# Split operands for the up layers of the last mixture of experts, with their weights split during attention

**Profiler page.** How to read it: one execution, slowest core, us unless ns; L and a number is a source line. 1 busy time by engine, 2 the same in 40 slices (tenths; PEclk the granted TensorE clock), 3 DMA queues, 4 the chain that set the end, 5 groups by cost and what they waited for, 6 DMA issues and landing times. The chain is left out here.

```text
span 2957.0 us, 35009 instructions
## 1 busy us (share of the span) xinstructions
PE 2598.5 (88%) x13324; PEld 1403.6 (47%) x13324; DVE 786.1 (27%) x1774; ACT 1493.3 (50%) x2164; POOL 470.8 (16%) x497
## 2 busy tenths in 40 slices
PE   6878399985867775999999999999969999999999
PEld 3657288873445553222222222222224656556655
DVE  3445322225636663210120121021110211112111
ACT  1222022212324453999999999999952222232221
POOL 0133400007623441100100010010001000000000
PEclk8989699997878886999999999999979999999999
DMA  5922266642101225200210120010030000000000
GB/s 211 421 92 73 101 249 234 233 165 75 40 22 63 73 88 136 67 19 10 69 31 16 33 61 19 10 39 18 8 115 17 22 22 22 0 22 22 15 8 8
DMA packets 102451, 217.97 MB, mean 74 GB/s; under 512 B 16748, under 2 KB 54892, under 8 KB 99708
## 3 DMA queue, kind: packets, MB, share of 16 engines
q1 hardware_dynamic: 96140, 198.95, 20.0%
q0 software_dynamic: 6144, 16.79, 1.8%
HBM read 126.02 MB, written 89.72 MB: 73 GB/s over the span
## 5 line engine op out<-in xcount | busy, mean ns | idle before, releaser
L1614 ACT ACTIVATE sm_prob<-sm_s 128x1024 f32<-128x1024 f32 (+3 forms) x1152 | 985.3, 1135 | 43.0 <-PE sm_s L1576 37.4
L1592 PE MATMUL sm_o<-sm_prob,s_vx 128*17 128x512 f32 (+3 forms) x4608 | 569.2, 566 | 15.3 <-POOL sm_prob L1556 8.2
L1576 PE MATMUL sm_s<-sm_qst,sm_kst 50*128 50x512 f32 (+3 forms) x2304 | 493.2, 468 | 36.2 <-DMA sm_qst<-shT 24.5
L1576 PEld LDWEIGHTS sm_s<-sm_qst,sm_kst 50*128 50x128 f32 x2304 | 208.8, 185 | 588.6 <-ACT sm_prob L1614 523.0
L1556 POOL TENSOR_SCALAR_AFFINE_SELECT sm_prob<-sm_prob 128x512 f32<-128x512 f32 x128 | 82.0, 640 | 903.2 <-ACT sm_prob L1614 903.2
L1627 DVE COPY sm_o_sb<-sm_o 128x512 f32<-128x512 f32 x32 | 22.1, 692 | 608.6 <-PE sm_o L1592 607.5
L1631 DVE RECIPROCAL sm_o_n<-sm_den 128x512 f32<-128x512 f32 x32 | 107.3, 3353 | 277.4 <-DMA sm_den<-den 277.4
L1930 DVE SCALAR_TENSOR_TENSOR s_xres<-f_dn,f_we,s_xres 128x192 f32<-128x192 f32 x128 | 47.5, 414 | 494.1 <-PE f_dn L1793 494.1
L1592 PEld LDWEIGHTS sm_o<-sm_prob,s_vx 128*17 128x17 f32 x4608 | 76.5, 95 | 163.3 <-issue 128.2
L696 PE MATMUL ex_u<-ex_xT,ex_w 128*128 128x256 f32 x624 | 142.9, 383 | 0.0
L735 ACT ACTIVATE ex_hid<-ex_u,ex_w 128x256 f32<-128x256 f32 x78 | 32.7, 470 | 216.8 <-PE ex_u L696 216.8
(11 more groups left out here) (285 smaller groups left out, 3156.0 us busy)
## 6 DMA issues: line engine op xcount, KB each, us to landing
xs<-l_zeros SPq DMA_DIRECT2D x16, 2176.0 KB, 49.5
ex_w<-w2s SPq DMA_DIRECT2D x39, 640.0 KB, 5.8
ex_w<-in_w SPq DMA_DIRECT2D x39, 514.0 KB, 3.7
ex_xt<-xs SPq DMA_DIRECT2D x39, 256.0 KB, 2.7
xs<-ex_y SPq DMA_DIRECT2D x39, 256.0 KB, 2.4
kT<-pq_turned SPq DMA_DIRECT2D x8, 1024.0 KB, 4.4
qT<-pq_turned SPq DMA_DIRECT2D x8, 1024.0 KB, 4.1
sm_kst<-kT SPq DMA_DIRECT2D x64, 128.0 KB, 3.1
```

The lines of the kernel that those rows point to most:

```text
L1576: last = nc.tensor.matmul(ps_s[m % PAIRS][:, a, q0:], kst[64 * a:64 * a + 50, g % 2, pair, kc * CH + j * P:kc * CH + (j + 1) * P], qst[64 ...
L1592: last = nc.tensor.matmul(ps_o[u % 2][32 * h:32 * h + VW, q0:], vx[:, kc, j, (g * GH + h) * VW:(g * GH + h + 1) * VW], prob[:, n % RING, h ...
L1614: nc.scalar.activation(prob[:, n % RING, 2 * pair:2 * pair + 2, q0:], ps_s[(2 * n + pair) % PAIRS][:, :, q0:], ACT.Exp).then_inc(exp_done, 1)
```

**Old kernel.**

| | before |
|---|---|
| time, median of 3 runs | 2959.95 us |
| time of the profiled execution | 2958.73 us |
| its span in the trace | 2957.0 us |
| last stage (first projection's load to the end) | 2196.6 to 2957.0 us |
| TensorE busy, whole span | 2598.5 us (88%) |
| ScalarE busy, whole span | 1493.3 us (50%) |
| VectorE busy, whole span | 786.1 us (27%) |
| exponentials of the attention stage, L1614 on ScalarE | 985.3 us |
| TensorE's granted clock, mean | 0.935 |

**Task.**

```python
# last sublayer, x: 4096 x 256 (float32)
scores = q @ k.T / 4; causal softmax per head (16 heads of 16)
ao = (softmax(scores) @ v) @ wo.T;  ao[:, :64] = 0;  x = x + ao
xf = rms(x) * n2_w
probs = softmax(xf @ gate_w.T);  the two best of 4 experts, renormalized -> wts
o0 = gelu(xf @ e0_up.T) @ e0_down.T
o1 = (silu(xf @ e1_w1.T) * (xf @ e1_w2.T)) @ e1_down.T
o2 = gelu(gelu(gelu(xf @ e2_l1.T) @ e2_l2.T) @ e2_l3.T) @ e2_l4.T
o3 = gelu(gelu(xf @ e3_down.T) @ e3_up.T) @ e3_out.T
moe = wts[:, 0] * o0 + wts[:, 1] * o1 + wts[:, 2] * o2 + wts[:, 3] * o3;  moe[:, :64] = 0
out = x + gate * moe       # hidden widths are 512, e3_down gives 256
```

**Change tried.** Each operand of an up layer becomes two float32r parts, a rounded one (hi) and the rest (lo), and each product becomes three matmuls: hi by hi, lo weight by hi input, hi weight by lo input. In `ffn1` VectorE splits the normalized input and the hidden layers that feed another up layer, two operations for each 128x512 block. The weights are split in `softmax`, one piece of 128x512 in each of the first 19 units; 4 pieces (`e2_l1`, `e0_up`) stay in SBUF, the other 15 go to DRAM and are loaded at the start of `ffn1`, with a signal for each layer. Small inputs of `ffn1` are loaded during `softmax`. The buffers of plain hidden layers are fewer, `oT` has one buffer in place of two, and `junk` and the waits of `target_free` are gone.

```diff
+UPS = ("e2_l1", "e0_up", "e2_l2", "e3_down", "e2_l3", "e3_up", "e1_w1", "e1_w2")
...
+PIECE = 512
+PIECES = sum(SIZE.values()) // PIECE                       # 19
+HELD = (SIZE["e2_l1"] + SIZE["e0_up"]) // PIECE            # 4
+REST = UPS[2:]
 # top_two
     nc.vector.tensor_tensor(b["log"][:], lg, wide(b["mx"][:]), ALU.subtract).then_inc(shifted, 1)
+    meanwhile()
     v.wait_ge(exp_done, c + 1)
 # softmax, queue
+                def store_piece(i):
+                    sp.wait_ge(w_lo, i + 1)
+                    if i >= HELD:
+                        sp.dma_start(d["wparts"][:, :, i * PIECE:(i + 1) * PIECE], wst[:].bitcast(F32)).then_inc(w_stored, 16)
+                    if i + 1 < PIECES:
+                        sp.dma_start(wraw[:], d["ups"][:, (i + 1) * PIECE:(i + 2) * PIECE]).then_inc(raw_loaded, 16)
...
+                for name, src in (("wo2", "wo2"), ("wg1", "wg1"), ("nw", "nw"), ("iota1", "iota")):
+                    sp.dma_start(s[name][:], d[src]).then_inc(late_loaded, 16)
+                sp.dma_start(wraw[:], d["ups"][:, 0:PIECE]).then_inc(raw_loaded, 16)
                 for u in range(UNITS):
...
                         sp.dma_start(d["oT"][rows, c * CH:(c + 1) * CH], o_n[32 * h:32 * h + HD, :]).then_inc(o_stored, 16)
+                    if u < PIECES:
+                        store_piece(u)
 # softmax, vector
                     nc.vector.tensor_tensor(o_n[:], o_n[:], o_sb[:], ALU.mult).then_inc(on_ready, 1)
+                    if u < PIECES:
+                        v.wait_ge(raw_loaded, 16 * u + 16)
+                        if u > HELD:
+                            v.wait_ge(w_stored, 16 * (u - HELD))
+                        hi, lo = (s["wheld"][:, i, u * PIECE:(u + 1) * PIECE] if u < HELD else wst[:, i] for i in range(2))
+                        nc.vector.tensor_copy(hi, wraw[:]).then_inc(w_hi, 1)
+                        v.wait_ge(w_hi, u + 1)
+                        nc.vector.tensor_tensor(lo, wraw[:], hi.bitcast(F32), ALU.subtract).then_inc(w_lo, 1)
 # ffn1, queue
+                sp.dma_start(oT[:], oT_d[0]).then_inc(oT_loaded, 16)
                 sp.dma_start(x3[:], x3_d[0]).then_inc(x3_loaded, 16)
-                for dst, src in large:
-                    sp.dma_start(dst[:], src).then_inc(loaded, 16)
+                load_weights("e2_l2")
+                sp.dma_start(downs[:], d["downs"]).then_inc(downs_loaded, 16)
+                for name in REST[1:]:
+                    load_weights(name)
 # ffn1, tensor
                 def up(c, st):
                     name, kt, outs, src, _, dst = st
-                    if src != "hT":
-                        pe.wait_ge(*read_by(c, last_writer[src]))
+                    if c == 0 and name in REST:
+                        pe.wait_ge(w_loaded[name], 16)
...
                         for k in range(kt):
-                            last = nc.tensor.matmul(up_ps[u % 4][:], w[name][:, k, j * P:(j + 1) * P], buf[src][:, k, :],
-                                                    start=k == 0, stop=k == kt - 1)
+                            if j == 0:
+                                pe.wait_ge(lo_ready[src], c * kt + k + 1)
+                            nc.tensor.matmul(up_ps[u % 4][:], weight(name, 0, k, j), parts[src][:, 0, k, :], start=k == 0, stop=False)
+                            nc.tensor.matmul(up_ps[u % 4][:], weight(name, 1, k, j), parts[src][:, 0, k, :], start=False, stop=False)
+                            last = nc.tensor.matmul(up_ps[u % 4][:], weight(name, 0, k, j), parts[src][:, 1, k, :], start=False, stop=k == kt - 1)
 # ffn1, tensor: the wait for loads and scaled down weights moves from the first up layer to the first down layer
-                    if c == 0:
-                        pe.wait_ge(loaded, 16 * len(large))
-                        pe.wait_ge(const_set, 3)
 # ffn1, vector
+                def split(to, k, src):
+                    nc.vector.tensor_copy(parts[to][:, 0, k, :], src).then_inc(hi_ready, 1)
+                    v.wait_ge(hi_ready, splits.up())
+                    nc.vector.tensor_tensor(parts[to][:, 1, k, :], src, parts[to][:, 0, k, :].bitcast(F32), ALU.subtract).then_inc(lo_ready[to], 1)
...
                 turn(0)
+                split_rows(0)
...
-                        if st[0] == "e1_w2":
+                        if st[0] in ("e2_l2", "e3_down"):
+                            split_hidden(c, st)
+                        elif st[0] == "e1_w2":
...
                                 turn(c + 1)
+                                split_rows(c + 1)
```

More of the change, by code:

```diff
@@ L49 @@
 W2ROW = H0 // P * D + D
+UPS = ("e2_l1", "e0_up", "e2_l2", "e3_down", "e2_l3", "e3_up", "e1_w1", "e1_w2")
+DOWNS = ("e0_down", "e1_down", "e2_l4", "e3_out")
+WIDE = dict(zip(UPS, (H1, H1, H1, D, H1, H1, H1, H1)))
+SIZE = dict(zip(UPS, (KH * H1, KH * H1, H1 // P * H1, KH * D, H1 // P * H1, KH * H1, KH * H1, KH * H1)))
+START = {n: sum(SIZE[m] for m in UPS[:i]) for i, n in enumerate(UPS)}
+PIECE = 512
+PIECES = sum(SIZE.values()) // PIECE
+HELD = (SIZE["e2_l1"] + SIZE["e0_up"]) // PIECE
+REST = UPS[2:]
 class Tally:
@@ L755, in experts_pass, with top_two @@
     release(nc, handles)
-def top_two(nc, v, lg, b, tiles, experts, eps, dve_seq, seq, shifted, exp_done, c, ready):
+def top_two(nc, v, lg, b, tiles, experts, eps, dve_seq, seq, shifted, exp_done, c, ready, meanwhile):
     wide = lambda ap: ap.unsqueeze(2).to_broadcast([P, tiles, experts])
@@ L1485, in softmax @@
         den = sb("den", [P, CH])
-        (zero_set, ones_set, s_done, exp_done, masked, pv_done, o_read, den_stored, den_spread, rec_ready, on_ready, o_stored) = (sem(x) for x in
-            ("zero_set", "ones_set", "s_done", "exp_done", "masked", "pv_done", "o_read", "den_stored", "den_spread", "rec_ready", "on_ready", "o_stored"))
+        wraw = sb("wraw", [P, PIECE])
+        wst = sb("wst", [P, 2, PIECE], F32R)
+        (zero_set, ones_set, s_done, exp_done, masked, pv_done, o_read, den_stored, den_spread, rec_ready, on_ready, o_stored,
+         raw_loaded, w_hi, w_lo, w_stored, late_loaded) = (sem(x) for x in
+            ("zero_set", "ones_set", "s_done", "exp_done", "masked", "pv_done", "o_read", "den_stored", "den_spread", "rec_ready", "on_ready", "o_stored",
+             "raw_loaded", "w_hi", "w_lo", "w_stored", "late_loaded"))
         k_loaded = [sem(f"k_loaded{c}") for c in range(NC)]
@@ L1545, in _ @@
                         sp.dma_start(d["oT"][rows, c * CH:(c + 1) * CH], o_n[32 * h:32 * h + HD, :]).then_inc(o_stored, 16)
+                    if u < PIECES:
+                        store_piece(u)
                 sp.wait_ge(o_stored, 64 * UNITS)
+                sp.wait_ge(w_stored, 16 * (PIECES - HELD))
+                sp.wait_ge(late_loaded, 64)
             @block.gpsimd
@@ L1642, in ffn1 @@
     stages = [("e2_l1", KH, HT, "hT", "gelu", "ha"), ("e0_up", KH, HT, "hT", "gelu", "hb"),
-              ("e2_l2", HT, HT, "ha", "gelu", "hc"), ("down", 0, "hb"),
-              ("e3_down", KH, KH, "hT", "gelu", "hz"), ("e2_l3", HT, HT, "hc", "gelu", "ha"),
-              ("e3_up", KH, HT, "hz", "gelu", "hb"), ("e1_w1", KH, HT, "hT", "silu", "hs"), ("down", 2, "ha"),
+              ("e2_l2", HT, HT, "l1", "gelu", "ha"), ("down", 0, "hb"),
+              ("e3_down", KH, KH, "hT", "gelu", "hc"), ("e2_l3", HT, HT, "l2", "gelu", "ha"),
+              ("e3_up", KH, HT, "z", "gelu", "hb"), ("e1_w1", KH, HT, "hT", "silu", "hc"), ("down", 2, "ha"),
               ("e1_w2", KH, HT, "hT", "times", "hc"), ("down", 3, "hb"), ("down", 1, "hc")]
+    split_of = {"e2_l1": "l1", "e2_l2": "l2", "e3_down": "z"}
     jobs, of_stage = [], {}
@@ L1662, in ffn1 @@
         tp = [ctx.enter_context(nc.psum_tensor(f"f1_tp{i}", [P, CH], F32)) for i in range(2)]
-        w = {n: sb("w_" + n, list(d["m_" + n].shape)) for n in UPS}
+        wrest = sb("wrest", [P, 2, (PIECES - HELD) * PIECE], F32R)
         downs = sb("downs", [P, E1, HT, KEEP])
-        wg = sb("wg", [P, KH, E1])
-        nw = sb("nw", [P, 2, KH])
-        iota = sb("iota", [P, E0])
+        wo, wg, nw, iota = s["wo2"], s["wg1"], s["nw"], s["iota1"]
         halfneg = sb("halfneg", [P, TILES])
         ssq, rms, mx, z = (sb(n, [P, TILES]) for n in ("ssq", "rms", "mx", "z"))
-        junk = sb("junk", [P, TILES, D])
         xh = sb("xh", [P, TILES, D])
         x3 = sb("x3", [P, TILES, D])
[L1673 to L1677, removed]
+        oT = sb("oT", [P, KH, CH])
+        hT = sb("hT", [P, KH, CH])
+        plain = {n: sb(n, [P, HT, CH]) for n in ("ha", "hb", "hc")}
+        pT = sb("pT", [P, 2, KH, CH], F32R)
+        pA, pB = (sb(n, [P, 2, HT, CH], F32R) for n in ("pA", "pB"))
+        parts = dict(hT=pT, l1=pA, l2=pB, z=pA)
         lgs, notnan, log, pr = (sb(n, [P, TILES, E1]) for n in ("lgs", "notnan", "log", "pr"))
@@ L1685, in ffn1, with weight @@
         we = sb("we", [P, TILES, E1])
-        (small_loaded, loaded, const_set, x3_loaded, x3_used, base_ready, ssq_ready, rms_ready, xhat_ready, trans_done, hT_act, hT_dve,
```

(99 more changed lines are left out.)

**Effect.** The kernel now needs 3.2% less time.

The kernel with the change takes 2865.78 us (median of 4 runs, 2862.23 to 2867.36) beside 2960.15 us before (median of 4): a ratio of 0.9682, 95% interval 0.9666 to 0.9699, so 94 us less. The forecast was 2826 us with a range of 2800 to 2872: the direction and the mechanism held, the gain is 94 us where 134 were foreseen. The profiled execution has a span of 2865.6 us.

The account below looks back on a forecast made before the run. TensorE's matmuls were taken to pace the last stage, ScalarE's exponentials the attention stage. 2960 less 134 (up layers) and 10 (stage start), plus 5 (gaps) and 5 (attention), gave 2826 us, range 2800 to 2872.

Parts of the forecast that it names:

- 0.213 us for a float32r matmul of 512 columns: Last stage, up layers: one cycle a column at full clock, 228 matmuls in 48.6 us a chunk, 134 us saved over eight.
- 5 us allowed for gaps: Last stage: 5 us added in all for gaps from the twelve VectorE splits a chunk.
- a bound of 0.26 us: Up layers: most a float32r matmul pair could take at full clock; at that price only about 48 us would be saved.
- Ten us at the start of the stage: Last stage's start: held first layers, waits per load and earlier small loads remove TensorE's 8.07 us wait; 10 us off.
- the split at two to three us: Start of the last stage: the first split of an input was to cost two to three us.
- The splits in the steady chunks: Last stage: twelve splits a chunk, about 18 us on a mostly idle VectorE, each covered by another layer or down layers.
- The splits of the weights during attention: Attention stage, paced by ScalarE's exponentials: nineteen weight splits fit mostly in the slack of VectorE and the queue; 5 us added.
- The strongest other side: Up layers: float32r on 128 rows keeps 0.43 us, 262 us more, about 3220 us; chance of slower overall 0.06.

**Why the prediction was right, and where it was off.**

**What made the kernel faster.** Two passes of plain float32 per product became three float32r matmuls: a chunk has 228 matmuls of 0.234 us in place of 152 passes of 0.430 us, and fell from 91.30 to 79.22 us, 96.6 us over the eight chunks, against 94 us measured on the whole. With plain products put back, and the rest of the change kept, the kernel took 2963.2 us, the time of before (ratio 1.0013, interval 1.0000 to 1.0026). So the number and the pace of TensorE's passes are the cause. The rest of the change comes out near nothing in that run: the last stage was 3.0 us shorter than before, the time from the last attention score to that stage's first load 2.2 us shorter, and the attention stage 4.9 us longer.

**The step that was mis-sized: 0.213 us for a float32r matmul of 512 columns.** The forecast took 134 us from 228 x 0.213 = 48.6 us a chunk. It had read the price from scores at half the granted clock (six matmuls, three pairs side by side, in 1.54 us, so 0.51 us a pair with the start-up), took one cycle a column from that, and scaled it to the full clock. Both clocks can be seen in the trace after: in the first chunk, at a granted clock of 0.50, float32r matmuls follow each other every 0.427 us, 512 cycles of 1.2 GHz; at full clock they follow every 0.234 us, where 512 cycles of 2.4 GHz are 0.213. That is 0.021 us for each of 1824 matmuls, 38 us, nearly the 40 us between 2826 and 2866 us. That this one term fits the whole difference is in part luck: the start of the stage gave some 6 us less than was forecast, and 5 us allowed for gaps were not needed. Cutting each matmul in two halves left the time nearly as it was (2868.7 us), so it is no cost of a matmul or of its weight load; bfloat16 parts in the same program gave 0.216 us a matmul and 2830.2 us, so it goes with float32r columns; what in them costs the time stays open. The forecast named a bound of 0.26 us from the same rows, and the truth lay between the bound and the likeliest case. The Trainium skill, "TensorE: Matmul & The Clock Gate", under "Step-by-step: what each phase is for", has one column enter the array in each cycle and names no type: the bfloat16 run and the half clock agree with it, float32r at full clock does not (562 cycles of 2.4 GHz for 512 columns), and the measurement decides.

**Ten us at the start of the stage: about four came.** The forecast held that weights kept on chip and a signal for each load would take off the 8.07 us in which TensorE waited for loads and for the scaling of the down weights, and that small loads would come earlier. That wait went, but TensorE waited 5.94 and 1.59 us for the first splits in its place. VectorE's first cast took 6.91 us beside GpSimd's scaling of 6.66 us, instead of 0.43. The start of the stage became about 2 us shorter, and the time from the last score to the stage's first load, where the small loads had been issued, fell from 18.8 to 16.7 us. With the scaling put after the split the cast took 0.42 us and the last stage was 7.1 us shorter. The forecast had counted the split at two to three us, the price of an engine that is alone. The Trainium skill, "SBUF — State Buffer", under "Who interferes with whom", says that VectorE and GpSimd share a pair of SBUF ports, that a VectorE cast can be in a mode that needs it, and that the one that issues first keeps it for its whole instruction while the other is blocked; the 6.91 us beside 6.66 us agree with it.

**The splits in the steady chunks: right.** Twelve splits a chunk were said to be covered by other layers. The list of waits shows none for TensorE after the first chunk's start, though VectorE is busy 115 us more in the last stage (122.4 to 237.7 us). The 5 us allowed for gaps weren't needed.

**The splits of the weights during attention: right.** Five us were allowed. From the first to the last score the stage took 1010.0 us before (1167.8 to 2177.8) and 1014.4 us after (1172.8 to 2187.2): 4.4 us. TensorE's waits for VectorE's copies of the attention output grew from 4.8 to 8.7 us there, which is most of it; that the splits cause these waits was not tried.

**The strongest other side** was that a float32r matmul on 128 rows would keep a pass of 0.43 us, 3220 us in all. It takes 0.234 us, so that fell.

Added up from the two profiled executions: -96.6 us in the chunks and -2.1 at the start of the last stage, -2.1 between the last score and the stage's first load, 4.4 us in the attention stage; 5.0 us lie ahead of the attention stage, where the change does nothing (its first score came at 1164.8 to 1172.8 us over the programs with the change). That is -91.4 us, the difference of the spans (2957.0 to 2865.6).

**What to carry to other kernels.**

Where a stage is bound by TensorE and a product of plain float32 is two passes of 0.43 us for 512 columns, three float32r matmuls at 0.234 us are a gain of 18% on the layer, and bfloat16 parts at 0.216 us of 25%, if their accuracy is enough. Take a matmul's price from rows of the same type and at the same granted clock; here half of the price at half clock (0.427 us) was 0.213 us, and the matmul took 0.234. When a wait at the head of a stage is taken away, look at what else must be done there: here a short VectorE operation met a long one of GpSimd, and one wait on GpSimd's side was worth 7 us.

**What the runs showed of the hardware.**

A float32r column at full granted clock costs about 0.46 ns (0.234 us for 512, 0.119 us for 256), a bfloat16 column 0.42 ns (0.216 us for 512); at half clock a float32r column costs 0.83 ns, one cycle. A VectorE operation can be held until a GpSimd operation that runs beside it has ended, however small it is: a cast of 512 columns took 6.91 us instead of 0.43, and an operation on 16 columns 5.13 us instead of 0.17, beside GpSimd operations of 6.66 and 6.77 us. Not every one is: an operation that read PSUM took 0.75 us, as it does alone, in the middle of a GpSimd operation of 6.68 us.
